# A graph layer's closing layer norm: GpSimd finishes every block of sums, ScalarE takes the last square roots, and the stores leave in other pieces

## The edit

GpSimd runs `normalise` for all seven parts and `roots` for two blocks (windows 0 to 7 and 8 to 14) where it had three of five. VectorE takes the statistics of 2 windows ahead of its last ten steps, of 3 windows in each of the first two, and the last nine in two calls. For windows 15 to 24 ScalarE takes the square root of the variances, VectorE the reciprocal and one Newton step. SyncE stores two early pieces, then windows 21 and 22, then 23 and the rows of the tail; ScalarE's queue stores windows 15 to 20 by pairs.

```diff
@@ -50,11 +50,9 @@
 
 PARTS = [(0, 5), (5, 5), (10, 5), (15, 3), (18, 3), (21, 2), (23, 2)]
 FINAL = 15
-OUTS = [(0, 5), (5, 5), (10, 5)]
+OUTS = [(0, 8), (8, 7)]
 BY_ACT, BY_POOL, BY_DVE = (15, 4), (19, 2), (21, 4)
 CHAIN, LATE = 6, 8
-MAGIC = 0x5F3759DF
-NEWTON = 3
 assert LANES * 2 == GROUPS and NB * B == STEPS and FULL == LANES - 1 and OP * OT == OE and OE * OG == E
 
 
@@ -214,7 +212,8 @@
         vare = sb("vare", [P, WINDOWS])
         nmean = sb("nmean", [P, FINAL])
         neghalf = sb("neghalf", [P, FINAL])
-        half = sb("half", [P, WINDOWS], I32)
+        epsc = sb("epsc", [P, 1])
+        dev = sb("dev", [P, WINDOWS])
         newt = sb("newt", [P, WINDOWS])
         rstd = sb("rstd", [P, WINDOWS])
         shift = sb("shift", [P, WINDOWS])
@@ -271,9 +270,8 @@
         msg_made, p_mm, merged = sem("msg_made"), sem("p_mm"), sem("merged")
 
         rd_made, y_made, ysum_made, stats_made = sem("rd_made"), sem("y_made"), sem("ysum_made"), sem("stats_made")
-        mv_made, root_steps, shift_made, o_st = sem("mv_made"), sem("root_steps"), sem("shift_made"), sem("o_st")
+        mv_made, sqrt_made, root_steps, shift_made, o_st = sem("mv_made"), sem("sqrt_made"), sem("root_steps"), sem("shift_made"), sem("o_st")
         neghalf_set, var_made, pow_made, dev_made = sem("neghalf_set"), sem("var_made"), sem("pow_made"), sem("dev_made")
-        last_y, last_ysum = sem("last_y"), sem("last_ysum")
         o_act, o_pool, o_dve = sem("o_act"), sem("o_pool"), sem("o_dve")
 
         block = ctx.enter_context(nc.Block())
@@ -380,13 +378,13 @@
             for w0, n in OUTS:
                 sp.wait_ge(o_act, w0 + n)
                 store_out(w0, n)
+            sp.wait_ge(o_dve, 2)
+            store_out(BY_DVE[0], 2)
             sp.wait_ge(o_dve, BY_DVE[1])
-            store_out(BY_DVE[0], BY_DVE[1] - 1)
+            store_out(BY_DVE[0] + 2, BY_DVE[1] - 3)
             for lo, hi in ((0, TAIL_SPRAY), (TAIL_SPRAY, TAIL)):
                 sp.dma_start(out[(WINDOWS - 1) * P + lo:(WINDOWS - 1) * P + hi, :], xres[lo:hi, WINDOWS - 1, :]).then_inc(o_st, 16)
-            sp.wait_ge(o_pool, BY_POOL[1])
-            store_out(*BY_POOL)
-            sp.wait_ge(o_st, 16 * (len(OUTS) + 5))
+            sp.wait_ge(o_st, 16 * (len(OUTS) + 7))
 
 
         @block.gpsimd
@@ -510,16 +508,17 @@
                 nc.gpsimd.tensor_tensor(shift[:, ws], nmean[:, ws], rstd[:, ws], ALU.mult).then_inc(dev_made, 1)
 
             nc.gpsimd.memset(neghalf[:, :], -0.5).then_inc(neghalf_set, 1)
+            nc.gpsimd.memset(epsc[:, :], LN_EPS).then_inc(neghalf_set, 1)
             pool.wait_ge(neghalf_set, 1)
             normalise(0)
             normalise(1)
+            normalise(2)
             roots(0)
-            normalise(2)
             normalise(3)
+            normalise(4)
             roots(1)
-            normalise(4)
             normalise(5)
-            roots(2)
+            normalise(6)
             pool.wait_ge(shift_made, 1)
             for w in range(BY_POOL[0], BY_POOL[0] + BY_POOL[1]):
                 nc.gpsimd.tensor_scalar(xres[:, w, :], xres[:, w, :], rstd[:, w:w + 1], shift[:, w:w + 1], ALU.mult, ALU.add).then_inc(o_pool, 1)
@@ -877,11 +876,16 @@
             for c, (w0, n) in enumerate(OUTS):
                 act.wait_ge(dev_made, c + 1)
                 finish(w0, n)
+            act.wait_ge(neghalf_set, 2)
+            act.wait_ge(mv_made, WINDOWS)
+            nc.scalar.activation(dev[:, FINAL:WINDOWS], mv[:, FINAL:WINDOWS, 1], ACT.Sqrt, bias=epsc[:, 0:1]).then_inc(sqrt_made, 1)
             act.wait_ge(shift_made, 1)
             finish(*BY_ACT)
-            w0, n = BY_ACT
-            act.wait_ge(o_act, w0 + n)
-            act.dma_start(out[w0 * P:(w0 + n) * P, :].rearrange("(w p) f -> p w f", p=P), xres[:, w0:w0 + n, :]).then_inc(o_st, 16)
+            for w0, n in ((BY_ACT[0], 2), (BY_ACT[0] + 2, 2), BY_POOL):
+                act.wait_ge(o_act, min(w0 + n, BY_ACT[0] + BY_ACT[1]))
+                if (w0, n) == BY_POOL:
+                    act.wait_ge(o_pool, BY_POOL[1])
+                act.dma_start(out[w0 * P:(w0 + n) * P, :].rearrange("(w p) f -> p w f", p=P), xres[:, w0:w0 + n, :]).then_inc(o_st, 16)
 
 
         @block.vector
@@ -1248,22 +1252,9 @@
                 dve.wait_ge(merged, GROUPS - 1 + w0 + n)
                 v.reciprocal(rden[:, w0:w0 + n, :], accW[:, w0:w0 + n, :, D]).then_inc(rd_made, 1)
 
-            def divide(c):
-
-                w0, n = PARTS[c]
-                a = accW[:, w0:w0 + n, :, 0:D].rearrange("p w h d -> p (w h) d")
-                dve.wait_ge(rd_made, c + 1)
-                v.tensor_tensor(a, a, rden[:, w0:w0 + n, :].rearrange("p w h -> p (w h)").unsqueeze(2).to_broadcast([P, n * H, D]),
-                                ALU.mult).then_inc(last_y, 1)
-                dve.wait_ge(last_y, 1)
-                x_ = xres[:, w0:w0 + n, :].rearrange("p w (h d) -> p (w h) d", h=H)
-                v.tensor_tensor(x_, a, x_, ALU.add).then_inc(last_ysum, 1)
-
             def statistics(w0, n):
 
-                dve.wait_ge(ysum_made, min(w0 + n, PARTS[-1][0]))
-                if w0 + n > PARTS[-1][0]:
-                    dve.wait_ge(last_ysum, 1)
+                dve.wait_ge(ysum_made, w0 + n)
                 for w in range(w0, w0 + n):
                     v.bn_stats(st[:, w, :], xres[:, w, :]).then_inc(stats_made, 1)
                 dve.wait_ge(stats_made, w0 + n)
@@ -1275,18 +1266,15 @@
                 ve, y, t = vare[:, w0:w1], rstd[:, w0:w1], newt[:, w0:w1]
                 dve.wait_ge(mv_made, w1)
                 v.tensor_scalar(ve, mv[:, w0:w1, 1], LN_EPS, None, ALU.add).then_inc(root_steps, 1)
-                dve.wait_ge(root_steps, 1)
-                v.tensor_scalar(half[:, w0:w1], ve.bitcast(I32), 1, None, ALU.arith_shift_right).then_inc(root_steps, 1)
+                dve.wait_ge(sqrt_made, 1)
+                v.reciprocal(y, dev[:, w0:w1]).then_inc(root_steps, 1)
                 dve.wait_ge(root_steps, 2)
-                v.tensor_scalar(y.bitcast(I32), half[:, w0:w1], -1.0, float(MAGIC), ALU.mult, ALU.add).then_inc(root_steps, 1)
-                for k in range(1, NEWTON + 1):
-                    dve.wait_ge(root_steps, 3 * k)
-                    v.scalar_tensor_tensor(out=t, in0=y, scalar=-0.5, in1=ve, op0=ALU.mult, op1=ALU.mult).then_inc(root_steps, 1)
-                    dve.wait_ge(root_steps, 3 * k + 1)
-                    v.tensor_tensor(t, t, y, ALU.mult).then_inc(root_steps, 1)
-                    dve.wait_ge(root_steps, 3 * k + 2)
-                    v.scalar_tensor_tensor(out=y, in0=t, scalar=1.5, in1=y, op0=ALU.add, op1=ALU.mult).then_inc(root_steps, 1)
-                dve.wait_ge(root_steps, 3 * NEWTON + 3)
+                v.scalar_tensor_tensor(out=t, in0=y, scalar=-0.5, in1=ve, op0=ALU.mult, op1=ALU.mult).then_inc(root_steps, 1)
+                dve.wait_ge(root_steps, 3)
+                v.tensor_tensor(t, t, y, ALU.mult).then_inc(root_steps, 1)
+                dve.wait_ge(root_steps, 4)
+                v.scalar_tensor_tensor(out=y, in0=t, scalar=1.5, in1=y, op0=ALU.add, op1=ALU.mult).then_inc(root_steps, 1)
+                dve.wait_ge(root_steps, 5)
                 v.scalar_tensor_tensor(out=shift[:, w0:w1], in0=mv[:, w0:w1, 0], scalar=-1.0, in1=y, op0=ALU.mult, op1=ALU.mult).then_inc(shift_made, 1)
 
             for s_, n in stored(WINDOWS):
@@ -1339,7 +1327,7 @@
             merge((NB - 1) * B - 1)
             shifted(NB - 1)
             inverse(2)
-            statistics(0, 5)
+            statistics(0, 2)
             for i in range(B):
                 s = (NB - 1) * B + i
                 message(s)
@@ -1347,12 +1335,14 @@
                     merge(s - 1)
                 if i in (3, 6, 8):
                     inverse({3: 3, 6: 4, 8: 5}[i])
-                statistics(5 + i, 1)
+                if i < 2:
+                    statistics(2 + 3 * i, 3)
+                else:
+                    statistics(6 + i, 1)
             merge(STEPS - 1)
             inverse(6)
-            statistics(15, 6)
-            divide(6)
-            statistics(21, 4)
+            statistics(16, 7)
+            statistics(23, 2)
             deviations(FINAL, WINDOWS)
             dve.wait_ge(shift_made, 1)
             for w in range(BY_DVE[0], WINDOWS):
```

## What the kernel has to compute

```python
h_all = jnp.einsum('nf,rof->rno', x, W).reshape(r, n, h, d)
h_src = h_all[edge_type, src]
h_dst = h_all[edge_type, dst]
scores = einsum('ehd,hd->eh', h_src, attn_src) + einsum('ehd,hd->eh', h_dst, attn_dst)
scores = jnp.where(scores > 0, scores, 0.2 * scores)
amax = jnp.maximum(segment_max(scores, dst, num_segments=n), 0.0)
w = jnp.exp(scores - amax[dst])
w = w / (segment_sum(w, dst, num_segments=n) + 1e-12)[dst]
out = segment_sum(h_src * w[..., None], dst, num_segments=n).reshape(n, h * d)
y = x + out
result = (y - mean(y)) / sqrt(var(y) + 1e-5)
```

## Where the time went without the edit

| what | before |
|---|---|
| time of the profiled execution, its span | 746.03 us, 744.3 us |
| mean granted TensorE clock | 0.935 |
| busy over the span: PE, DVE, ACT, POOL | 77%, 67%, 47%, 56% |
| last gather issued by GpSimd | 691.49 us |
| last merge ends | 726.45 us |
| VectorE's sum of windows 23 and 24 ends | 730.49 us |
| GpSimd's third block of roots, windows 10 to 14 | 728.08 to 730.55 us |
| statistics end, roots begin | 732.42, 732.45 us |
| scale and shift ready on three engines | 735.14 us |
| last store issued | 738.52 us |
| DMA engines busy, 739 to 741 us | 1.00 of the time, 314 GB/s |
| DMA engines busy, 741 to 743 us | 0.34 of the time, 116 GB/s |
| DMA engines busy, 743 to 744.3 us | 0.00 of the time |

### Its profile

How to read it: one execution, slowest core, us unless ns; L and a number is a source line. 1 busy time by engine, 2 the same in 40 slices (tenths; PEclk the granted TensorE clock), 3 DMA queues, 4 the chain that set the end, 5 groups by cost and what they waited for, 6 DMA issues and landing times.

```text
span 744.3 us, 13143 instructions
## 1 busy us (share of the span) xinstructions
PE 573.0 (77%) x2918; PEld 404.2 (54%) x2918; DVE 496.9 (67%) x1427; ACT 350.8 (47%) x1157; POOL 415.7 (56%) x468
## 2 busy tenths in 40 slices
PE   4999999999248777777778877777787777786660
PEld 4788888888124454545445544555454555454440
DVE  4642311111156887797869998878887888898895
ACT  2444444444403545545546555446454456455442
POOL 0100000000377777777777777777777777777793
PEclk9999999999756999999989999999999999999886
DMA  9555494443566777666776777676666776774113
GB/s 282 155 207 188 169 306 199 177 177 161 139 174 164 187 187 191 178 172 188 194 185 163 185 191 193 183 195 175 170 188 186 189 199 175 169 196 118 35 40 133
DMA packets 76888, 131.43 MB, mean 177 GB/s; under 512 B 44179, under 2 KB 52920, under 8 KB 73587
## 3 DMA queue, kind: packets, MB, share of 16 engines
q1 hardware_dynamic: 53348, 71.35, 30.0%
q0 software_dynamic: 19168, 55.52, 29.4%
q10 hardware_dynamic: 4294, 3.73, 1.6%
HBM read 97.44 MB, written 33.11 MB: 175 GB/s over the span
## 4 chain that ended last, share of the span: by engine, by line
POOL 28%; PE 28%; issue 23%; DVE 9%; DMA 7%; ACT 1%; POOLq 1%; DVEq 1%; SPq 0%; ACTq 0%
POOL G L480 28%; PE psH L572 19%; DMA G<-table,idx 6%; PE psH L707 4%; DVE M L1224 2%; PE psE L562 2%; POOLq L476 1%; DMA Wnat<-in_W 1%; PE psH L542 1%; DVE st L1268 1%; DVE accW L1243 1%; DVE ohT L1141 1%; PE psX L551 1%; DMA sdst_d<-sdo 1%; PE psE L675 1%
## 5 line engine op out<-in xcount | busy, mean ns | idle before, releaser
L480 POOL DMA_INDIRECT G<-table,idx x392 | 376.5, 961 | 283.4 <-DMA sdst_d<-sdo 164.0
L707 PE MATMUL psH<-M,onehot 128*128 128x264 f32 x880 | 256.1, 420 | 70.1 <-DVE M L1224 68.9
L707 PEld LDWEIGHTS psH<-M,onehot 128*128 128x128 f32 x880 | 165.3, 202 | 120.9 <-issue 55.6
L798 ACT ACTIVATE apart<-iota_f,negslot 128x128 f32<-128x128 f32 x440 | 151.9, 393 | 9.2 <-DMA sdst_d<-sdo 5.6
L1224 DVE TENSOR_TENSOR M<-G,psH 128x528 f32<-128x528 f32 x220 | 151.5, 696 | 0.5 <-PE psH L698 0.4
L572 PE MATMUL psH<-WTh,xT 128*128 128x512 f32 x400 | 137.3, 405 | 0.0
L1243 DVE TENSOR_TENSOR accW<-psH,accW 128x264 f32 x220 | 94.6, 430 | 33.3 <-PE psH L707 24.0
L772 ACT COPY hbuf<-psH 128x512 f32<-128x512 f32 x100 | 58.8, 588 | 88.7 <-PE psH L572 88.7
L806 ACT ACTIVATE onehot<-apart 128x256 f32<-128x256 f32 x220 | 88.2, 401 | 5.8 <-PE psH L707 5.8
L572 PEld LDWEIGHTS psH<-WTh,xT 128*128 128x128 f32 x400 | 75.3, 188 | 16.2 <-issue 0.2
L838 ACT COPY ssx<-G 128x16 f32 x220 | 30.1, 204 | 107.9 <-POOLq L471 90.2
(11 more groups left out here) (173 smaller groups left out, 476.1 us busy)
## 6 DMA issues: line engine op xcount, KB each, us to landing
table<-hbuf SPq DMA_DIRECT2D x24, 1088.0 KB, 4.1
drow<-dst_d SPq DMA_DIRECT2D x22, 640.0 KB, 6.6
sdw<-sdst_d SPq DMA_DIRECT2D x220, 48.0 KB
typ<-typ_d SPq DMA_DIRECT2D x44, 160.0 KB
G<-table,idx POOLq DMA_INDIRECT x392
msk<-mask_d SPq DMA_DIRECT2D x22, 160.0 KB
xres<-in_x ACTq DMA_DIRECT2D x6, 512.0 KB, 9.3
Wnat<-in_W SPq DMA_DIRECT2D x8, 256.0 KB, 10.2
```

The source lines that it names most:

```text
L480: nc.gpsimd.indirect_dma_start(G[:, g % RING, t, :], None, table, bass.IndirectOffsetOnAxis(ap=idx[:, g, t:t + 1], axis=0)).then_inc(gath[ ...
L707: mm = nc.tensor.matmul(psP[s % 2][:, 0:ROW], onehot[:, s % HOTS, t, :], M[:, s % MSGS, t, :], start=t == 0, stop=t == T - 1)
L798: a_ = nc.scalar.activation(apart[:, s % 2, t, :], iota_f[:, :], ACT.Abs, bias=negslot[:, s, t:t + 1])
```

## On the chip

The kernel now needs 0.83% more time.

The kernel after takes 752.09 us, the median of 5 runs (750.02 to 752.61), against 746.31 us of the kernel before on the same chip (here 5 runs, 744.72 to 748.77). The ratio is 1.0083, 95% interval 1.0064 to 1.0101: slower, by some 6.2 us by the ratio (746.31 x 0.0083) and by 5.8 us between the medians. Its profiled execution took 751.13 us with a span of 749.4 us and a mean granted clock of 0.933.

The account below looks back on a forecast made before the run. After the last gather, VectorE's message and merge steps bound the kernel, then a serial tail. Statistics, roots and stores, 0.3 - 1.35 - 1.1 = -2.15 us, gave about 744.2 us, 8 in 10 between 742.6 and 746.1.

Parts of the forecast that it names:

- the new order: GpSimd's tail: third block of sums ahead of first roots; sums of 21 and 22 done near 728.9, 23 and 24 near 731.3.
- The table load: Before ScalarE's square root in the tail: a possible load of 1.28 us, taken as hidden, with ScalarE idle from about 730.3.
- the roots: Last statistics to scaling: of VectorE's 13 small steps six stay, plus a ScalarE trip of about 0.3 us; 1.35 us saved.
- strongest way to a slower kernel: Tail: load behind the statistics wait, second ahead of scaling, 2.6 us; with GpSimd 0.7 us later, about 747.4 us.
- The stores: End of kernel: data end near 5.6 us after scaling begins instead of 6.7; taken as 1.1 us saved.
- The last store: End of kernel: issued on ScalarE's queue about 3.0 us into the scaling; before, 3.4 us after scaling began.
- GpSimd's last sums: Windows 23 and 24, done near 731.3 where VectorE had its own at 730.49; VectorE waits for them.
- the statistics: After the last sums: seven, then two, end near 732.7 for 732.42 before, +0.3 us.

## Afterwards

### Why the prediction was wrong

The forecast was 744.2 us (742.6 to 746.1) against 746.31 us before, a gain of 2.15 us. The kernel after took 752.09 us, ratio 1.0083 (1.0064 to 1.0101).

**The main cause: VectorE stood still behind GpSimd's divisions and sums.** The change lets GpSimd make the third block of normalised sums (`normalise(2)`, five divisions and five sums) ahead of the first roots. At that moment VectorE multiplies a window of the accumulator by `alpha`, a small factor for each head. Both lie in SBUF, the memory of the kernel's tiles. In the kernel before, GpSimd was then at its roots and the multiplication took 0.43 us; in the kernel after it took 5.19 us and ended 0.29 us behind GpSimd's last sum. With `alpha` held in PSUM, the memory that TensorE's products go to, and everything else as in the change, it took 0.42 us and the kernel fell to 745.06 us, ratio 1.0013 to the kernel before. With the kernel before left as it was and only those two GpSimd calls exchanged, it took 4.82 us and the kernel 749.01 us, ratio 1.0073. The prediction named the new order, but moved only GpSimd's own times by it. The step that failed was taking VectorE's instructions at the durations that they have beside other work of GpSimd: the ten steps up to the last merge stood in its sum at nothing, and from `dif`, the subtraction that opens them, to the last merge they took 27.58 us for 21.34.

The Trainium skill, page "SBUF — State Buffer", section "Who interferes with whom", says that a VectorE instruction with two SBUF inputs contends with a GpSimd instruction that reads SBUF, and one with at most one such input doesn't, outside the two-port modes. The trace agrees for GpSimd's divisions and sums, with 5.19 against 0.42 us. The section calls the shared ports an exclusive lock; here VectorE did not get through between two instructions either, but waited for some eight in a row (three divisions and five sums). For GpSimd's power, which reads SBUF too, the trace doesn't agree: in the kernel before a VectorE multiplication of 128x512 with both inputs in SBUF took 0.66 us wholly inside a power of 1.18 us, and with only the two GpSimd calls exchanged, where GpSimd was idle beside it, the same 0.66 us.

**TensorE's full clock came back later.** TensorE had worked at 0.50 of its clock (1.2 GHz) ahead of the stop already. It waited 5.39 us for the next message, then worked at 0.50 again from 716 to 724 us, where the kernel with `alpha` in PSUM and the kernel before had 1.00. From `dif` to the last merge 5.94 us were lost against the kernel with `alpha` in PSUM, 4.77 us in the multiplication and 1.2 us in later steps, beside this lower clock.

**The table load was not hidden.** The prediction took the 1.28 us as hidden, since at the start of the kernel the load ran ahead of the wait for its operand. In the tail it ran at 737.55 us, behind the wait for the last statistics, though ScalarE had been idle for 2.86 us. So the roots went from 2.72 to 2.79 us, where 1.35 us less was forecast. The prediction had this as half of its strongest way to a slower kernel, which was a load behind the wait and a second one ahead of the scaling; the second one didn't come. With one dummy square root ahead of that wait they took 1.45 us, 1.27 us less than before, and the time fell from 745.06 to 743.84 us: the saving was sized nearly right, and the place of the load was the error. (Six small steps of VectorE stay, but 1.35 us comes out with five of them; that is right, as the first runs beside ScalarE's root.) The Trainium skill, page "ScalarE: Activation LUTs", section "Step-by-step: what each stage is for", has the compiler put the load right before its ACTIVATE. The trace agrees in the tail, where the load ended 0.02 us ahead of the square root. At the start of the kernel before the load ended 2.25 us ahead of ScalarE's first copy, which waited for a matmul; why that load came ahead of its wait and the later one behind it was not tried.

**The stores did not set the end.** The prediction credited 1.1 us to them. They did end 1.0 us sooner after the scaling began (6.5 us for 7.5 us), but the span ends with GpSimd's closing drain, 8.94 us from the issue of its last scaling: 9.16 us from scaling to end before, 9.14 us after. With the new stores alone in the kernel before the ratio was 1.0003 (0.9990 to 1.0015). With GpSimd's two last scalings given to VectorE, beside `alpha` in PSUM and the early load, the stretch fell to 6.50 us and the kernel to 741.4 us, ratio 0.9957. The profile before had shown data until about 741.8 us and an end at 744.3 us; those 2.5 us were the hint, and went unasked. The last store was also not ScalarE's at 3.0 us into the scaling, as the prediction had it, but SyncE's, issued at 3.8 us.

**What held.** VectorE did wait for GpSimd's last sums (2.04 us idle), and the statistics ended later by what was forecast: 0.3 us, and from the last merge to the last statistics it took 6.24 us for 5.97.

**A small term that was missing.** Without the stop the ten last steps took 0.3 us longer than before (21.64 for 21.34). TensorE's clock was low for longer there as well, 0.65 from 712 to 716 us for 0.92 before; the cause was not tried.

With those terms the sum is 5.9 for the stop and the steps behind it, 0.3 for the other steps, 0.3 for the statistics, 0.1 for the roots and 0 for the stores: 6.6 us, against 6.2 us by the ratio and 5.8 us between the medians.

### What to carry to other kernels

Before an instruction stream of GpSimd is reordered, list what VectorE does beside it. A VectorE instruction with both inputs in SBUF may be stopped for a whole run of GpSimd's, as this multiplication was, and moving one small operand to PSUM removed that here. Put one dummy call of a new ScalarE function ahead of the wait for its real input (1.2 us here). Ask what the span ends with before speeding up stores: here it was GpSimd's closing drain, which was over later than all stores.

### What the runs showed that was not expected

- GpSimd's closing drain took 8.83 to 8.95 us in all seven kernels, also in the one where it began 10.7 us ahead of the end. In the six kernels in which GpSimd scaled two windows at the end, it was over last and the span ended with it. Why it takes so long is open.
- Three small VectorE instructions on 8 partitions with SBUF inputs took 0.55 to 0.68 us beside GpSimd's divisions and sums, for 0.14 to 0.22 us elsewhere, while the multiplication on 128 partitions waited for the whole run of them. What makes the difference was not tried. A power of GpSimd stopped none: in the kernel before the multiplication by `alpha` began inside one and took 0.43 us.
- It goes the other way too. In the kernel before GpSimd's last small product on 128x5 took 0.66 us beside a VectorE sum of two SBUF inputs, and 0.20 us in the kernel with only the two GpSimd calls exchanged, where it ran clear of that sum.
- Four scalings on VectorE took 1.81 us beside GpSimd's two, and six took 2.03 us with GpSimd idle: 0.45 against 0.34 us each.
- GpSimd's power took 1.18 us for 5 columns, 1.49 us for 7 and 1.68 us for 8.
